# A four-layer graph stack on one core: two norms moved to GpSimd, half an add moved ahead, three row flips one step later

## The diff under test

For all batches but the last, the norms of groups 2 and 3 of layer 3 are done by GpSimd and no longer by VectorE. VectorE adds the columns 1024 to 1535 of tile 1 before it waits for the last flips, and only the columns 1536 to 2047 behind them. The flips at positions 9, 10 and 11 stand one step later in the product on TensorE.

```diff
-    FLIP_AFTER = {(2, 14): (8, 10), (3, 2): (10, 11), (3, 6): (11, 12)}
+    FLIP_AFTER = {(2, 14): (8, 9), (3, 2): (9, 10), (3, 6): (10, 11), (3, 10): (11, 12)}
...
+            def begin_second_tile(b):
+
+                dve.wait_ge(row_loaded[K_slot(T - 2)], K_loaded(b, T - 2))
+                add_columns(1, POOL_COLS, (T - SLOTS) * P)
+
             def batch(b, is_last):
...
                 add_columns(0, (T - SLOTS) * P, N).then_inc(dve_added, 1)
                 restart()
-                add_row(1)
+                add_columns(1, (T - SLOTS) * P, N).then_inc(dve_added, 1)
...
                 if not is_last:
-                    normalise_L3(b, 2)
-                    normalise_L3(b, 3)
+                    begin_second_tile(b + 1)
...
             begin_first_tile(0)
+            begin_second_tile(0)
...
+                def normalise_L3(g):
+
+                    pool.wait_ge(rstd_ready, b * X_ALL + (X_L3 + g + 1))
+                    for t in range(g * G, (g + 1) * G):
+                        last = pool.tensor_scalar(xb[:, t, :], yv[g % 2][:, t - g * G, :], moments[:, t, 0:1],
+                                                  rstd[:, t:t + 1], ALU.subtract, ALU.mult)
+                    last.then_inc(x_ready, 1)
+                    pool.wait_ge(x_ready, b * X_ALL + (X_L3 + g + 1))
+
                 for g in range(NG):
                     if g == 2 and not is_last:
                         begin_first_tile(b + 1)
...
                     if g == 2 and not is_last:
                         begin_second_tile(b + 1)
+                    if g >= 2 and not is_last:
+                        normalise_L3(g)
```

## The program it belongs to

```python
# x: (8, 2048, 64), adj: (8, 2048, 2048)
# layer 0
Ws = 0.5 * (W + swapaxes(W, -1, -2)); K = Ws * sigmoid(U @ U.T)
d = rsqrt(maximum(K.sum(-1), 1e-12)); y = w_scale * einsum(K * d[:, :, None] * d[:, None, :], x)
x = layernorm(x + y)
# layer 1: three times relu(adj @ (h @ W + b)), then (h @ Wout + bout) * mask;  x = layernorm(x + y)
# layer 2: (adj @ x) / column sums of adj @ Wn + x @ Ws + bias;                 x = layernorm(x + y)
# layer 3
a = adj + eye; dinv = a.sum(-1) ** -0.5
x = layernorm(x + relu(einsum(dinv[:, :, None] * a * dinv[:, None, :], x @ W)))
```

## The kernel as it stood

| what | value |
|---|---|
| measured, median of 3 | 2283.08 us (2279.1 to 2283.59) |
| profiled execution, its own time | 2278.64 us |
| its span in the trace | 2276.9 us |
| TensorE busy | 2142.4 us (94%) |
| VectorE busy | 1856.2 us (82%) |
| ScalarE busy | 1298.9 us (57%) |
| GpSimd busy | 736.0 us (32%) |
| chain that ended last, by engine | PE 64%, DVE 25%, issue 3%, ACT 3%, DMA 2%, POOL 1% |

### Its profile

How to read it: one execution, slowest core, us unless ns; L and a number is a source line. 1 busy time by engine, 2 the same in 40 slices (tenths; PEclk the granted TensorE clock), 3 DMA queues, 4 the chain that set the end, 5 groups by cost and what they waited for, 6 DMA issues and landing times.

```text
span 2276.9 us, 30272 instructions
## 1 busy us (share of the span) xinstructions
PE 2142.4 (94%) x10520; PEld 1203.9 (53%) x10520; DVE 1856.2 (82%) x3883; ACT 1298.9 (57%) x1642; POOL 736.0 (32%) x601
## 2 busy tenths in 40 slices
PE   6899998999889998899998999989998899989998
PEld 5258542585426844268442784427744287433863
DVE  2999689996899958999599995998859888698974
ACT  6677246772477715767167660667517675176740
POOL 1800348003470034700356003740138301282022
PEclk9999999999999999999999999999999999999999
DMA  7720565205752067420683207722177122670000
GB/s 273 239 38 2 93 215 183 38 1 93 236 161 38 1 102 251 138 38 1 109 273 110 38 6 142 271 73 38 26 167 261 38 38 46 167 259 1 1 1 10
DMA packets 567531, 239.88 MB, mean 105 GB/s; under 512 B 539990, under 2 KB 540884, under 8 KB 553428
## 3 DMA queue, kind: packets, MB, share of 16 engines
q1 hardware_dynamic: 567380, 237.95, 40.4%
HBM read 233.57 MB, written 18.87 MB: 111 GB/s over the span
## 4 chain that ended last, share of the span: by engine, by line
PE 64%; DVE 25%; issue 3%; ACT 3%; DMA 2%; POOL 1%; SPq 1%; POOLq 0%; DVEq 0%
PE ps L540 22%; DVE work L1015 11%; PE ps L552 10%; PE ps L554 10%; PE ps L553 10%; DVE work L991 6%; PE ps L566 3%; DVE adjT L1006 3%; PE ps L656 3%; DMA rows<-in_adj 2%; PE ps L502 2%; PE ps L644 1%; PE ps L576 1%; DVE xa L984 1%; POOL rstd L1300 1%
## 5 line engine op out<-in xcount | busy, mean ns | idle before, releaser
L1147 DVE TENSOR_TENSOR adj_lo<-adjT,adj_hi 128x1024 fp32r<-128x1024 f32 x512 | 614.1, 1223 | 68.4 <-PE ps L554 36.0
L860 ACT ACTIVATE adj_hi<-adjT 128x1024 fp32r<-128x1024 f32 x512 | 541.1, 1060 | 171.4 <-PE ps L554 171.4
L1300 POOL TENSOR_TENSOR rstd<-var,neghalf 128x4 f32<-128x4 f32 (+1 forms) x136 | 142.7, 1049 | 1373.8 <-DVE var L978 1124.5
L552 PE MATMUL ps<-adj_hi,msg_hi 128*128 128x512 f32 x1024 | 408.8, 399 | 1.0
L554 PE MATMUL ps<-adj_hi,msg_lo 128*128 128x512 f32 x1024 | 399.2, 390 | 0.0
L553 PE MATMUL ps<-adj_lo,msg_hi 128*128 128x512 f32 x1024 | 398.8, 390 | 0.0
L789 ACT ACTIVATE ps<-ps 128x1024 f32<-128x1024 f32 x256 | 259.1, 1015 | 120.3 <-PE ps L516 120.1
L834 ACT ACTIVATE work<-ps 128x512 f32<-128x512 f32 x96 | 57.2, 596 | 469.2 <-PE ps L540 406.4
L1316 POOL TENSOR_TENSOR work<-rows,adjT 128x1024 f32<-128x1024 f32 x128 | 302.6, 2364 | 57.6 <-DMA rows<-in_adj 42.3
L1015 DVE SCALAR_TENSOR_TENSOR work<-ps,work 128x1024 f32<-128x1024 f32 x256 | 305.9, 1222 | 17.4 <-ACT ps L789 10.2
L576 PE MATMUL ps<-work,xs 128*64 128x512 f32 x1024 | 260.3, 610 | 9.0 <-ACT xs L809 9.0
(11 more groups left out here) (105 smaller groups left out, 2296.3 us busy)
## 6 DMA issues: line engine op xcount, KB each, us to landing
rows<-in_adj SPq DMA_DIRECT2D x108, 1024.0 KB, 4.9
rows<-in_adj SPq DMA_DIRECT2D x80, 512.0 KB, 5.5
rows<-in_adj SPq DMA_DIRECT2D x112, 256.0 KB, 4.6
relaid<-in_adj SPq DMA_DIRECT2D x56, 256.0 KB, 5.1
rows<-relaid SPq DMA_DIRECT2D x14, 768.0 KB, 4.3
work<-in_adj SPq DMA_DIRECT2D x28, 256.0 KB, 4.5
xa<-in_x SPq DMA_DIRECT2D x32, 128.0 KB, 2.6
half_sums<-work SPq DMA_DIRECT2D x256, 0.5 KB, 2.1
```

The lines of the kernel that those rows point to most:

```text
L552: pe.matmul(ps[:, g, :], msg_hi[:, k, :], adj_hi[:, h, o, :], start=(k == 0), stop=False)
L860: act.activation(adj_hi[:, n % HI_SLOTS, :, :], piece(n), ACT.Copy).then_inc(hi_ready, 1)
L1147: dve.tensor_sub(adj_lo[:, n % LO_SLOTS, :, :], piece(n), adj_hi[:, n % HI_SLOTS, :, :].bitcast(fp32)).then_inc(lo_ready, 1)
L1300: pool.tensor_tensor(dst, base, neghalf[:, 0:cols], ALU.pow).then_inc(done, 1)
```

## Expected

TensorE was taken to set the time at the seven joins between batches, all later work hanging on its last flip. Sum: 2283 - 13 (hole filled) - 1 (half add) = 2269 us, range 2264 to 2277.

## On the chip

The edit cost 0.91% of the run time.

The changed kernel took 2305.11 us (2301.22 to 2306.37) against 2283.34 us (2279.1 to 2284.09) of the kernel before in the same runs: a ratio of 1.0091 with a 95% interval of 1.0078 to 1.0103. It is slower by 21.8 us, where 2269 us had been forecast. The profiled executions lie further apart than the medians (spans of 2304.5 and 2276.9 us).

What follows compares the result with a forecast made beforehand.

Steps and rivals of the forecast that it cites:

- the hole on TensorE: At each join TensorE waits 2.39 us for row 9; a 1.94 us product step fills it, 13 us in all.
- The later flips of rows 10 and 11: In TensorE's product before each join: nobody waited for these flips, so doing them later was given no cost.
- Eight norm operations on GpSimd at 0.42 us: Behind GpSimd's 2.36 us add: norms take 3.4 us, ending a little ahead of the next batch's first degree.
- the rival to the forecast: At each join, norms cost 10 us, GpSimd some 5 us late, under 2 slack: about 2294 us; chance of slower 0.06.
- Half of tile 1's add ahead of the last flip: On VectorE, about 0.6 of 1.22 us leaves from behind the last flip; counted 0.15 us a join, 1 us in all.

## Afterwards

### Why the prediction was wrong

The forecast was 2269 us, faster, and the kernel took 2305.11 us against 2283.34 us. The main cause is that the later flips make the left half of row 14 land late, and that the norms on GpSimd stand behind the add of tile 1 that waits for it. The first inverse root of the degree in the next batch, which ScalarE and then TensorE wait for, stands behind both. With that half loaded two places earlier in the DMA queue, ahead of the loads of rows 13 and 12, and nothing else altered, the changed kernel took 2268.7 us; with six of the eight norm operations left out instead, it also took 2268.7 us. Each of the two costs alone is far smaller: with the flips of rows 9 to 11 put back and the norms kept on GpSimd the kernel took 2286.31 us, and with the later flips alone, the norms left on VectorE, 2290.38 us, both against 2284.22 us of the kernel before beside them. The first of these differences lies within the noise; the second is a loss of 6 us although the hole on TensorE was filled.

The two costs add up against one slack. Call the place where one batch hands over to the next a join; there are seven. At the third join of the kernel before, GpSimd stood idle for 4.54 us until the degree was there (`dl` is its inverse root):

```profile
891.15 0.56 POOL L1300 TENSOR_TENSOR dl<-deg,neghalf 128x1 f32<-128x1 f32 x1 [4.54 <-DVE deg L1054]
```

In the changed kernel the add of tile 1 came 3.7 us later there, and the norms behind it took 6.5 us. Together that is 5.7 us more than the slack; counted from the release of the last flip (the start of the matmuls that wait for its copy), the inverse root came 5.5 us later.

- **The hole on TensorE: the mechanism was right, the size in part by luck.** About 13 us were forecast from putting a step of the product, 1.94 us long, ahead of the flip of row 9. The stretch from layer 3's first post stage to the last flip's release shrank from 28.35 to 26.50 us a join, 12.9 us in all. But of the 15.1 us that TensorE waited for rows, the forecast put only 0.7 us at the start of the kernel, where 3.6 us lie. The holes at the seven joins were 0.79 to 2.39 us long, 11.5 us in all, and the rest of the stretch became a little shorter too, which nobody had counted: at the third join it shrank by 2.66 us for a hole of 2.39 us.
- **The later flips of rows 10 and 11 cost nothing, since nobody waited for them: this step failed.** Nobody waited for the flips, but a flip frees a row slot, and loads stand behind it. The left half of row 14 is issued behind the flip of row 11. At the third join it was issued 11.2 us ahead of the last flip's release before and 9.1 us ahead after, and then took 7.8 us to land; GpSimd's add of tile 1, which had waited for nothing, waited 1.2 to 4.0 us at every join, 3.0 us on average. The later flips alone, on the kernel before, took 2290.38 us against 2284.22 us. Why the load was also longer under way than before (it had at most 6.2 us there) was not tried. The later flips are not all of it: with the flips put back, the load was issued 11.2 us ahead again, and yet at two of the seven joins it took 7.95 and 7.76 us and landed late.
- **Eight norm operations on GpSimd at 0.42 us: mis-sized.** They took 45.0 us for 56, 0.80 us on average; the median was 0.58 us. The same operation takes VectorE 0.31 us. The Trainium skill, "GPSIMD Engine Reference", introduction, calls VectorE roughly twice as fast for ordinary elementwise arithmetic; 0.58 against 0.31 us agrees.
- **What GpSimd's lateness costs: the rival to the forecast had the path, with a wrong cause and too low a price.** It supposed norms of 10 us, under 2 us of slack behind the inverse root, and 2294 us. The norms took 6.5 us at the third join; the rest of the delay was the late add. The first inverse root of the degree came 8.9 us after the last flip's release there, 5.2 us behind its degree. ScalarE waits for it in order, ahead of the copies that free TensorE's flips, so TensorE stood for 5.49 us. And then it came back at half clock, which is the last section's subject. The slack was smaller than supposed: at the fourth join an inverse root 2.4 us later than before made the next batch's first product 1.7 us later.
- **Half of tile 1's add ahead of the last flip: small, as forecast, and smaller still.** 0.15 us a join was counted, and 0.07 us was seen. At the third join of the kernel with the left half of row 14 loaded earlier, where the add waited for nothing, the degree was ready 3.23 us after the last flip's release instead of 3.30 us.

### What to carry to other kernels

Before work that nobody waits for is put off, follow what it frees: a slot, then the loads queued behind that slot, and then whoever reads the last of them, counted against the end that the change brings nearer. Work moved to an engine with idle time should be placed against that engine's next deadline, with the waits ahead of it. A load that one early reader needs belongs ahead of loads with later readers; here two places in the queue turned 2305 us into 2269 us.

### What the runs showed of the hardware

TensorE's clock fell with the new idle time. In the changed kernel at the third join (stretch, length, busy of PE, PEld, DVE, ACT and POOL, granted clock, DMA share, GB/s):

```profile
901.00:906.00 5.00, 0.00 (x0) 0.00 (x0) 2.58 (x4) 0.68 (x2) 4.81 (x7) 0.98 0.20 45
906.00:908.00 2.00, 1.70 (x6) 1.24 (x7) 0.00 (x0) 1.22 (x3) 2.00 (x2) 0.50 0.97 245
908.00:910.00 2.00, 2.00 (x9) 1.14 (x9) 0.58 (x1) 1.74 (x4) 2.00 (x2) 0.71 0.99 401
910.00:912.00 2.00, 2.00 (x13) 0.87 (x10) 1.88 (x4) 0.96 (x2) 0.45 (x1) 1.00 0.96 406
```

After 5.49 us without a matmul the granted clock was 0.50, the level of 1.2 GHz, and four flips took 1.09 us. At the fourth join the idle time was 2.87 us, the clock stayed at 1.00, and the same four took 0.63 us. From the first matmul after the idle time to the next batch's first product it was 3.26 us at the third join and 1.85 us at the fourth. So the fourth join lost only 1.7 us up to its first product, which came 9.24 us after the last flip's release instead of 7.50 us.

With the flips of rows 9 to 11 put back, two joins were late as well. There the first inverse root of the degree started only 0.5 us later than at this fourth join, but took 1.4 us instead of 0.57 us and so ended 1.4 us later. TensorE idled for 4.26 us and ran on at 0.50, and the first product came 12.35 us after the last flip's release, 3.1 us later than at the fourth join. So a wait on this path that is a little longer can cost more than its own length. The length of the idle time does not decide alone: in the same run, at the third join, the clock fell to 0.50 behind a hole of 2.05 us, and a step of the product took 3.22 us instead of 1.94 us, while the kernel before kept 1.00 behind its hole of 2.39 us.

VectorE and GpSimd also held each other up. VectorE's adds behind the last flip at the third join of the changed kernel, then GpSimd's first norm:

```profile
895.80 1.73 DVE L991 TENSOR_TENSOR work<-rows,adjT 128x512 f32<-128x512 f32 x1 [1.66 <-issue]
...
897.45 0.68 DVE L991 TENSOR_TENSOR work<-rows,adjT 128x512 f32<-128x512 f32 x1
```

```profile
896.96 1.54 POOL L1399 TENSOR_SCALAR xb<-work,moments,rstd 128x64 f32<-128x64 f32 x1
```

The first add took 1.73 us instead of 0.68: it ended at 897.53, 0.55 us after GpSimd's add of tile 1, which started at 894.63, had ended at 896.98. The GpSimd norm that started at 896.96, while VectorE's two adds ran, took 1.54 us instead of 0.58. The Trainium skill, "SBUF — State Buffer", section "SBUF: two separate sides", states that the two engines share a pair of SBUF ports under an exclusive lock, held for a whole instruction, which a VectorE operation with two SBUF inputs also takes against a GpSimd operation that reads SBUF; these rows agree. In the kernel before, GpSimd was idle at the last flip's release, and the add there took 0.69 us.
